# Decode scales in ScalarE registers, and three PSUM banks shared by the K and V projections

### Which function is being tuned?

```python
xn = _layernorm(x)
Q = relu(xn @ Wq.T + bq) * decay ; K = relu(xn @ Wk.T + bk) * decay ; V = xn @ Wv.T + bv   # 16 heads of 128
KV = einsum('bhnd,bhne->bhde', K, V) ; Z = 1 / (Q @ K.sum(axis=2) + 1e-6)
attn = ((Q @ KV) * Z) @ Wo.T + bo
gate, up = xn @ lut[gate_idx].T, xn @ lut[up_idx].T              # weights are indices 0..15 into lut, INTER = 5504
ffn = (silu(gate) * up) @ lut[down_idx].T
return x + attn + ffn
```

### What was edited?

Three things change. The eight decode scales are loaded once into ScalarE registers, and the decode ACTIVATE takes its scale from a register (the bias stays in SBUF). From unit 8 on, K and V take the three banks ps_o, pp0, pp1 in turn, K, V, K, V and so on: the matmuls of K(u) now wait for the eviction of V(u-2), before of K(u-2), and the matmuls of V(u) wait for the eviction of K(u-1), before of V(u-1). And of the K^T V matmuls that open the accumulation, only the first one of each bank has the start flag, where before every head's had it. The Q banks are reordered to fit.

```diff
         ps_o = ps("ps_o", [128, 512], F32)
         bank = kvb + pp
-        qbank = [pp[0], ps_o, pp[1]]
+        qbank = [ps_o, pp[0], pp[1]]
+        kvbank = [ps_o, pp[0], pp[1]]
         obank = [pp[1], ps_o]
         kbank = [pp[0], kvb[2], kvb[3]]
-        kpair = [pp[0], ps_o]
...
+        rsc = []
...
                 scalar.activation(out[:], gi[k % 2][:].bitcast(BF16), AF.Abs, bias=bi8[:, p : p + 1],
-                                  scale=sc8[:, p : p + 1]).then_inc(s_pl, 1)
+                                  scale=rsc[p]).then_inc(s_pl, 1)
...
+        def k_bank(u):
+            return kbank[u % 3] if u < 8 else kvbank[2 * (u - 8) % 3]
+
+        def v_bank(u):
+            return pp[1] if u < 8 else kvbank[(2 * (u - 8) + 1) % 3]
+
         def k_mm(tensor, u, nxt=None):
...
                 if u >= 3:
                     tensor.wait_ge(s_ke, u - 2)
-            else:
-                tensor.wait_ge(s_ke, u - 1)
+            elif u > 8:
+                tensor.wait_ge(s_ve, u - 1)
...
-            kb = kbank[u % 3] if u < 8 else kpair[u % 2]
+            kb = k_bank(u)
...
@@ v_mm
-            if u > 0:
+            if 0 < u < 8:
                 tensor.wait_ge(s_ve, u)
+            elif u >= 8:
+                tensor.wait_ge(s_ke, u)
+            vp = v_bank(u)
...
-                i = tensor.matmul(pp[1][:], xT(t, dc), wv_bf[:, j, dc, :],
+                i = tensor.matmul(vp[:], xT(t, dc), wv_bf[:, j, dc, :],
...
@@ kv_mm
-                st, sp = t == 0, t == NT - 1
+                st, sp = t == 0 and h in (0, 3, 6, 9, 12), t == NT - 1
...
@@ scalar
+                for p in range(8):
+                    rsc.append(scalar.alloc_register(f"rsc{p}"))
                 scalar.wait_ge(s_lut, 16)
...
                 scalar.wait_ge(s_sc8, 1)
+                for p in range(8):
+                    scalar.reg_load(rsc[p], sc8[0:1, p : p + 1].bitcast(I32))
                 dec_act(scalar, 2)
...
@@ tensor
-                tensor.wait_ge(s_ke, NU - 1)
+                tensor.wait_ge(s_ve, NU - 1)
...
                         if g == 1:
                             tensor.wait_ge(s_ke, NU)
+                        elif g == 2:
+                            tensor.wait_ge(s_ve, NU)
                         elif g >= 3:
                             tensor.wait_ge(s_qe, g - 2)
```

More of the change, by code:

```diff
@@ L542, in v_evict @@
             t = unit(u)[0]
-            scalar.activation(vbuf[u % 2][:, :, 0:128], pp[1][:].rearrange("p (a b) -> p a b", a=4),
+            scalar.activation(vbuf[u % 2][:, :, 0:128], v_bank(u)[:].rearrange("p (a b) -> p a b", a=4),
                               AF.Copy, scale=dk_sb[:, t : t + 1]).then_inc(s_ve, 1)
```

### Where does the old version spend its time?

The page is one execution under the profiler, slowest core; times in us unless marked ns, Lnnn a source line. Parts: engine busy times, 40 slices in busy tenths (PEclk is TensorE's granted clock), DMA queues, the critical chain, the costliest instruction groups (busy, mean ns, idle before and its releaser), DMA issues.

```text
span 2108.8 us, 30823 instructions; the slowest of 8 cores (2102.7 to 2108.8 us)
## 1 busy us (share of the span) xinstructions
PE 2058.0 (98%) x10049; PEld 952.3 (45%) x10049; DVE 1802.6 (85%) x2237; ACT 1938.7 (92%) x1166; POOL 166.6 (8%) x289
## 2 busy tenths in 40 slices
PE   5999999999999999999999999999999999999998
PEld 2444444444444444444444444444444444444443
DVE  4677888888889888898998899899898989999886
ACT  5799999999999999999999899999999999999895
POOL 1200000000000000001000000000001012111120
PEclk9999999999999999999999999999999999999999
DMA  9991144343344334339434445554555568688763
GB/s 209 202 208 71 62 120 121 100 122 109 120 128 132 93 118 120 120 120 182 118 112 149 150 151 159 144 166 143 164 149 156 159 204 226 210 212 227 213 178 98
DMA packets 150527, 313.49 MB, mean 149 GB/s; under 512 B 76386, under 2 KB 76514, under 8 KB 146146
## 3 DMA queue, kind: packets, MB, share of 16 engines
q1 hardware_dynamic: 110770, 176.25, 27.9%
q0 software_dynamic: 39600, 135.28, 25.7%
HBM read 253.82 MB, written 74.97 MB: 156 GB/s over the span
## 4 chain that ended last, share of the span: by engine, by line
PE 80%; DVEq 6%; DVE 5%; DMA 3%; ACT 3%; issue 3%; ACTq 0%; SPq 0%; POOL 0%; POOLq 0%
PE kvb L998 24%; PE pp L520 15%; PE pp L505 7%; PE kvb L1026 7%; PE ps_o L505 7%; PE pp L998 5%; DVEq L404 4%; PE pp L979 3%; PE pp L1026 3%; PE kvb L1012 2%; DVE wdec L405 2%; ACT pln L366 2%; PE ps_o L979 2%; PE ps_o L1026 1%; DMA wk_bf<-wk 1%
## 5 line engine op out<-in xcount | busy, mean ns | idle before, releaser
L366 ACT ACTIVATE pln<-gi,bi,sc 128x2048 uint16<-128x2048 bf16 x870 | 1764.4, 2086 | 106.0 <-DVE wdec L405 104.4
L405 DVE TENSOR_TENSOR wdec<-wdec,pln 128x2048 uint16<-128x2048 uint16 x903 | 1106.1, 1225 | 132.3 <-ACT pln L366 54.3
L998 PE MATMUL kvb<-xown,wring 128*128 128x512 bf16 x2304 | 506.7, 379 | 0.0
L520 PE MATMUL pp<-wv_bf,xmid 128*128 128x512 bf16 x1536 | 347.1, 379 | 12.8 <-ACT vbuf L543 12.4
L998 PEld LDWEIGHTS kvb<-xown,wring 128*128 128x128 bf16 x2304 | 223.8, 98 | 262.5
L520 PEld LDWEIGHTS pp<-wv_bf,xmid 128*128 128x128 bf16 x1536 | 149.2, 98 | 197.5 <-issue 20.6
L1026 PE MATMUL kvb<-w3r,hT 128*128 128x512 bf16 x820 | 201.0, 379 | 0.0
L337 POOL DMA_DIRECT2D gi<-gidx x110 | 62.9, 572 | 1582.5 <-ACT pln L366 1209.9
L505 PE MATMUL pp<-wk_bf,xmid 128*128 128x512 bf16 x768 | 173.5, 379 | 0.0
L505 PE MATMUL ps_o<-wk_bf,xmid 128*128 128x512 bf16 x768 | 173.5, 379 | 0.0
L1026 PEld LDWEIGHTS kvb<-w3r,hT 128*128 128x128 bf16 x820 | 80.2, 98 | 96.8
(11 more groups left out here) (115 smaller groups left out, 1486.9 us busy)
## 6 DMA issues: line engine op xcount, KB each, us to landing
gi<-gidx POOLq DMA_DIRECT2D x110, 512.0 KB, 4.2
wring<-wh SPq DMA_DIRECT2D x86, 512.0 KB, 3.7
wh<-wdec POOLq DMA_DIRECT2D x67, 512.0 KB, 4.1
xt<-xb SPq DMA_DIRECT2D x32, 1024.0 KB, 7.9
wh<-wdec SPq DMA_DIRECT2D x60, 512.0 KB, 4.1
w3r<-wh SPq DMA_DIRECT2D x41, 512.0 KB, 7.8
gi<-gidx SPq DMA_DIRECT2D x19, 512.0 KB, 7.5
wk_bf<-wk POOLq DMA_DIRECT2D x16, 512.0 KB, 32.0
```

What stands on the lines that cost most here:

```text
L366: scalar.activation(out[:], gi[k % 2][:].bitcast(BF16), AF.Abs, bias=bi8[:, p : p + 1], scale=sc8[:, p : p + 1]).then_inc(s_pl, 1)
L405: vector.tensor_tensor(wdec[k % 2][:], wdec[k % 2][:], pln[(7 * k + m) % NS][:], ALU.min).then_inc(s_mn, 1)
L520: i = tensor.matmul(pp[1][:], xT(t, dc), wv_bf[:, j, dc, :], start=(dc == 0), stop=(dc == DC - 1))
L998: i = tensor.matmul(bank[g % 6][:], wring[k % 3][:, dc * 128 : (dc + 1) * 128], xown[:, dc, h2 * 512 : (h2 + 1) * 512], start=(dc == 0), s ...
```

### How fast was the old version?

| what | value |
|---|---|
| time, median of 3 runs | 2111.53 us (2111.09 to 2206.59) |
| span of the profiled execution, slowest core (core 3) | 2108.8 us; the cores from 2102.7 to 2108.8 us; no time of this execution by itself is given beside the span |
| TensorE matmul busy | 2058.0 us, 98% |
| ScalarE busy | 1938.7 us, 92% |
| VectorE busy | 1802.6 us, 85% |
| granted TensorE clock, core means | 0.995 to 0.999 |
| chain that ended last | PE 80%, DVEq 6%, DVE 5%, DMA 3%, ACT 3%, issue 3% |

### What was expected?

The prediction took TensorE to bound the kernel nearly everywhere. Rotation gains 11.5 us, the register scale's 1 us is taken back by its loads, start flags cost nothing: 2111.5 - 11.5 = 2100 us, between 2088 and 2113.

### Faster or slower?

New time over old: 0.9895, so faster.

The changed kernel takes 0.9895 of the time before (95% interval 0.9876 to 0.9915): 1.05% less, 22 us of 2111.5. The span of the profiled execution went from 2108.8 to 2086.8 us.

A forecast was written before the change was run, and what follows sets the result against it.

The forecast's parts named there:

- which wait goes, and that it reaches the end: K and V stretch, 100 to 1000 us: rotation removes V matmuls' 14.7 us wait for ScalarE's eviction; dense TensorE carries the gain through.
- the rotation, 11.5 us foreseen: K and V stretch: of 14.7 us of V waits, 11.5 us counted as gain, since ScalarE barely keeps up.
- the new slack: K and V matmuls after the rotation: slack some 3.6 us longer than V had, covering every wait, none longer than 2.3 us.
- the register scale, 1 us foreseen: 870 decode activations of 2086 ns on ScalarE: shortening them gains only 1 us, as ScalarE is not the bound after rotation.
- that wait was said merely to move along with the rest: End of the kernel: TensorE's 4.9 us wait for the last decoded tile moves along with the gain.
- cost of the loads: Start of the kernel: the eight register loads take back the 1 us given to the register scale.
- The rival: Decode on ScalarE: register scale adds 100 ns per activation, 87 us more work, about 2135 us; slower by over 2% given 0.04.

### Why the prediction had the right wait and half of the gain

**The main cause.** About two thirds of the 22 us come from the bank rotation. Before, V had one PSUM bank, and its matmuls stood still 11 times between 100 and 1000 us, 14.7 us in all, until ScalarE had evicted the V before. One such stop in the kernel before: ScalarE, held up by 1.50 us for VectorE and then busy with decode activations, starts the eviction at 529.80 us, and the V matmuls, for which TensorE has stood idle for 2.14 us, start when it is done.

```profile
523.83 4.08 ACT L366 ACTIVATE pln<-gi,bi,sc 128x2048 uint16<-128x2048 bf16 x2 [1.50 <-DVE wdec L405]
527.82 2.08 ACT L366 ACTIVATE wdec<-gi,bi,sc 128x2048 uint16<-128x2048 bf16 x1
529.80 0.67 ACT L543 ACTIVATE vbuf<-pp,dk_sb 128x512 bf16<-128x512 f32 x1
```

```profile
530.62 3.61 PE L520 MATMUL pp<-wv_bf,xmid 128*128 128x512 bf16 x16 [2.14 <-ACT vbuf L543]
```

With the rotation alone, scales left in SBUF, the kernel took 0.993 of the time (14.8 us less) and 1.4 to 2.6 us of waits were left in that stretch. The other third is the register scale: alone it gave 0.9964 (7.6 us), and the two multiply to 0.9894, where the whole change measured 0.9895.

**Right: which wait goes, and that it reaches the end.** The prediction said that the V wait is what the K and V stretch loses, that the rotation removes it and that the gain is kept because TensorE is dense afterwards. The gate and up matmuls begin 17.0 us earlier, 13.0 with the rotation alone, and take exactly as long as before.

**Nearly right: the rotation, 11.5 us foreseen, 14.8 measured (9.7 to 19.8).** The prediction cut the 14.7 us because ScalarE, 863 of 900 us busy, would barely keep up and waits would come back elsewhere. With the rotation alone 2.6 us did on the slowest core; 1.5 of them are V matmuls waiting for VectorE to evict the K before, a wait that the prediction held to be covered by the new slack. What it missed is that a wait costs more than its idle time: a matmul lasts 379 ns, but 16 in a row take 3.62 us, so one follows another after 216 ns, and each stop loses about 163 ns of overlap beside the idle time the trace shows. An estimate from these rows: with 11 stops before and 6 with the rotation alone, 14.7 - 2.6 + 5 x 0.163 = 12.9 us, and gate and up began 13.0 us earlier. For the whole change, with one stop of 0.4 us left, the same sum gives 15.9 of the 17.0 us; about 1 us is not accounted for.

**The step that failed: the register scale, 1 us foreseen and taken back by its loads, 7.6 measured (4.4 to 10.6).** The reasoning was that ScalarE is not the bound once the banks rotate, so its shorter activations would buy next to nothing. No row before showed how much a register saves; each decode activation became 90 ns shorter. Added to the rotation, with the start flags, that gave 8.6 us on the span of the slowest core (2095.4 to 2086.8 us): 4.0 before gate and up begin, where the 2.6 us of small waits fell to 0.4, and 4.6 behind that. This second place could be seen before: the last decoded tile holds TensorE for 4.9 us at the end, and that wait was said merely to move along with the rest. It does not. With the shorter activations the last tile comes earlier against the matmuls, which leaves 2.8 us of wait. And the prediction had no term for the clock: behind the 4.9 us wait the granted clock was a mix of 1.2 and 2.4 GHz (mean 0.63 in the 4.5 us after it), behind the 2.8 us wait it stayed at 2.4 GHz, which gave 2.9 us more from the slowest core before to the slowest after. With the register scale taken back for the down-product tiles only, the 4.9 us wait and the lower clock returned on all eight cores, and the kernel took 2093.28 to 2094.75 us where the changed kernel took 2089.1 and 2089.45. By the prediction's own sum the time would have been 2100 us; with the rotation alone it is 0.993 of 2111.5, or 2097 us, and the 2089 us are reached only with the part that was put at nothing.

**No cost of the loads is seen.** At the start ScalarE shows a gap of 1.8 us before its first decode activation that was not there before, where the eight register loads stand. TensorE's waits on ScalarE's normalised rows and on the weights in the first 100 us are about as before (12.7 and 6.3 us, 10.5 and 8.0 before), and the first K matmuls that the rotation touches begin at 102.5 us in both kernels.

**The rival did not come.** Slower activations by a register operand would have made the kernel 2135 us; they became faster.

**What stays open.** The register scale alone gave 7.6 us, of which the slowest core's trace places 3.3 behind the start of gate and up and 2.4 before it; its interval is too wide to divide further. Behind its 2.7 us wait at the end the clock fell on three of eight cores, behind a wait as long in the changed kernel on none; why is not shown. Neither the start flags nor the reordered Q banks were timed alone.

### What carries over to other kernels?

When one engine is nearly always busy, list its few waits by what ends them, and give the buffer behind the largest one more slack: here three shared banks in place of two for K and one for V, without more memory, were worth 14.8 us (9.7 to 19.8). For an off-path engine that got faster, do not multiply: 870 activations at 90 ns freed 75 us of ScalarE and brought 7.6 alone, so ask instead which piece of its work something waits for, the last piece above all. A wait of the matmul engine is worth its idle time, the lost overlap, and possibly a slower clock after it.

### What did the runs show of the hardware?

- A 128 x 2048 activation with scale and bias in SBUF took 2086 ns, with the scale in a register 1996. Back to back, three took 6.07 and 5.79 us, one each (6.07 - 2.09) / 2 = 1.99 and (5.79 - 2.00) / 2 = 1.90 us. Timelines of the K and V stretch, before and after:

```profile
616.41 6.07 ACT L366 ACTIVATE pln<-gi,bi,sc 128x2048 uint16<-128x2048 bf16 x3
```

```profile
605.15 5.79 ACT L368 ACTIVATE pln<-gi,bi 128x2048 uint16<-128x2048 bf16 x3
```

- In the same place of the program, a TensorE wait of 4.8 to 5.4 us was followed by slowed matmuls on every core of the three kernels that had it (24 of 24); one of 2.7 to 2.9 us on none of eight cores of the changed kernel, and on three of eight with the register scale alone.
- TensorE's busy time fell by 5.5 us (2058.0 to 2052.5) with the same 10049 matmuls. The lost overlap at ten stops (1.6 us, the estimate above) and the lower clock at the end (2.9 us) stand in it as busy time and make up most of that, so a busy share of 98% hid a part of what the waits cost.
